# A GpSimd memset behind each gather in place of the landing waits, in an embedding and pairwise bilinear tower

### What is the reference?

```python
e = jnp.stack([tbl_0[ids[:, 0]], ..., tbl_39[ids[:, 39]]], axis=1)
p = inputs[:, rowidx]
q = inputs[:, colidx]
z = jnp.einsum('bie,fie,bif->bi', p, param, q)
h = jnp.concatenate([z, dense_ctx], axis=1)
h = jnp.maximum(h @ W_top1 + b_top1, 0.0)   # 796 -> 512
h = jnp.maximum(h @ W_top2 + b_top2, 0.0)   # 512 -> 256
y = h @ W_top3                              # 256 -> 1
```

### What does the change do?

Behind every gather, GpSimd writes zeros to a 128x128 f32 tile `pad` that nothing reads. Ahead of each such memset stands a wait for the memset before it. The wait for the landing of each half tile is gone. TensorE still waits for the landing of a whole tile ahead of its transposes.

```diff
+        pad = sb("pad", [P, P])
...
+        paced = sem("paced")
...
             pool.wait_ge(idx_in, 16)
+            paused = 0
             for tile in GATHERED:
...
                             out=rows[:, slot, t, E * f:E * f + E], out_offset=None, in_=tables[m * 2 + f],
                             in_offset=bass.IndirectOffsetOnAxis(ap=idx_now[:, c % 2, col:col + 1], axis=0),
                         ).then_inc(gathered[slot], 16)
-                    if c > 0 or m > 0 or f > 0:
-
-                        pool.wait_ge(gathered[slot], 16 * BT * (f + 1 + 2 * (use - 1)))
+
+                        if paused > 0:
+                            pool.wait_ge(paced, paused)
+                        nc.gpsimd.memset(pad[:, :], 0.0).then_inc(paced, 1)
+                        paused += 1
```

### What did one profiled run look like?

One profiled execution on the slowest core, in us unless ns is written; L12 is line 12 of the kernel. 1 busy time (PEld: TensorE's weight loads), 2 busy tenths in 40 slices (PEclk: granted clock), 3 DMA queues, 4 the chain that ended last, 5 costly groups with the idle time before them and its releaser, 6 DMA issues.

```text
span 1260.2 us, 23705 instructions
## 1 busy us (share of the span) xinstructions
PE 1226.7 (97%) x6064; PEld 481.3 (38%) x6064; DVE 1022.7 (81%) x1680; ACT 1018.3 (81%) x7945; POOL 578.1 (46%) x615
## 2 busy tenths in 40 slices
PE   6789999999999999999999999999999999999999
PEld 3233443333333443433344333333343333343333
DVE  5869999999887777789887788779889687788980
ACT  0059988777488989999958998899969898999981
POOL 5555555555555555555555545555325553000000
PEclk9989999999999999999999999999999999999999
DMA  6311422132221222222221222222222122111100
GB/s 173 95 47 45 144 72 71 45 95 64 72 70 50 70 69 54 64 72 62 72 68 49 73 68 72 50 65 73 55 60 72 46 71 66 50 30 49 44 2 0
DMA packets 33200, 80.88 MB, mean 64 GB/s; under 512 B 11772, under 2 KB 12284, under 8 KB 32936
## 3 DMA queue, kind: packets, MB, share of 16 engines
q1 hardware_dynamic: 12320, 57.17, 14.0%
q0 software_dynamic: 19456, 19.96, 7.8%
q10 hardware_dynamic: 1288, 2.24, 0.6%
HBM read 79.32 MB, written 0.01 MB: 63 GB/s over the span
## 4 chain that ended last, share of the span: by engine, by line
PE 78%; ACT 14%; POOL 3%; DMA 3%; issue 2%; DVE 0%; another core or an unknown queue 0%; ACTq 0%; POOLq 0%
PE ring L727 34%; PE z_ps L750 16%; PE ring L732 14%; ACT wide_prod L541 14%; PE ring L756 8%; POOL rows L481 3%; PE ring L701 2%; DMA rows<-tbl,idx_now 2%; PE ring L760 2%; ACT e_t L502 1%; PE ring L763 0%; DMA idx_now<-idx 0%; PE ring L708 0%; DVE prod L606 0%
## 5 line engine op out<-in xcount | busy, mean ns | idle before, releaser
L541 ACT ACTIVATE wide_prod<-wide_prod 128x64 f32<-128x64 f32 x3904 | 933.2, 243 | 36.4 <-DVE wide_prod L619 25.0
L481 POOL DMA_INDIRECT rows<-tbl,idx_now x608 | 577.3, 949 | 481.1 <-DMA rows<-tbl,idx_now 292.9
L541 ACT ACTIVATION_READ_ACCUMULATOR wide_prod<-wide_prod 128x1 f32 x3904 | 741.9, 190 | 9.5 <-issue 8.9
L606 DVE TENSOR_TENSOR prod<-ring,e_t 128x512 f32<-128x512 f32 x1008 | 629.5, 681 | 132.8 <-PE ring L727 85.0
L727 PE MATMUL ring<-e_t,w 64*128 64x512 f32 x2176 | 561.8, 609 | 5.3 <-ACT e_t L502 4.2
L619 DVE TENSOR_TENSOR wide_prod<-ring,rows 128x512 f32<-128x512 f32 x512 | 327.7, 681 | 43.3 <-PE ring L732 24.2
L727 PEld LDWEIGHTS ring<-e_t,w 64*128 64x128 f32 x2176 | 214.8, 187 | 295.1 <-issue 194.7
L732 PE MATMUL ring<-w,e_t 64*128 64x512 f32 x1024 | 290.1, 605 | 5.8 <-DVE wide_prod L619 3.1
L750 PE MATMUL z_ps<-prod,strip 128*32 128x512 f32 x2096 | 254.5, 600 | 0.0
L732 PEld LDWEIGHTS ring<-w,e_t 64*128 64x128 f32 x1024 | 107.6, 186 | 138.5 <-issue 83.2
L502 ACT ACTIVATE e_t<-ring 128x512 f32<-128x512 f32 x80 | 45.1, 591 | 106.4 <-PE ring L701 47.9
(11 more groups left out here) (23 smaller groups left out, 79.4 us busy)
## 6 DMA issues: line engine op xcount, KB each, us to landing
w<-weights SPq DMA_DIRECT2D x64, 768.0 KB
rows<-tbl,idx_now POOLq DMA_INDIRECT x608
w<-weights SPq DMA_DIRECT2D x4, 512.0 KB
z_t<-tbl SPq DMA_DIRECT2D x8, 224.0 KB
w<-w1z SPq DMA_DIRECT2D x1, 1792.0 KB
h<-hot_ids ACTq DMA_DIRECT2D x6, 256.0 KB
z_t<-hot_ids ACTq DMA_DIRECT2D x2, 256.0 KB
w<-w2p SPq DMA_DIRECT2D x1, 512.0 KB
```

Of the source, the lines that this page charges most:

```text
L481: nc.gpsimd.indirect_dma_start(out=rows[:, slot, t, E * f:E * f + E], out_offset=None, in_=tables[m * 2 + f], in_offset=bass.IndirectOffse ...
L541: last = nc.scalar.activation(products, products, ACT.Copy, accum_out=z_b[:, h, t, col:col + 1])
L606: nc.vector.tensor_tensor(dst[:, j, :], ring[:, bank, :], e_t[:, k, :], ALU.mult).then_inc(t_free, 1)
```

### How long did it take before?

| | |
|---|---|
| time, median of 3 runs | 1264.46 us (1262.85 to 1268.68) |
| the profiled execution's own time | 1261.96 us |
| its span | 1260.2 us |
| TensorE matmul busy | 1226.7 us (97%) |
| VectorE busy | 1022.7 us (81%) |
| ScalarE busy | 1018.3 us (81%) |
| GpSimd busy | 578.1 us (46%) |
| GpSimd waiting for gathers to land | 292.9 us, 142 times |
| mean granted TensorE clock | 0.996 |

### Faster or slower?

The edit cost 33.3% of the run time.

| | before | after |
|---|---|---|
| time, median of 10 runs each | 1262.52 us (1258.41 to 1268.68) | 1682.85 us (1679.12 to 1689.04) |
| span of the profiled execution | 1260.2 us | 1681.2 us |
| TensorE matmul busy | 1226.7 us | 1412.8 us |
| VectorE / ScalarE busy | 1022.7 / 1018.3 us | 1036.0 / 1062.0 us |
| mean granted TensorE clock | 0.996 | 0.875 |

The changed kernel takes 1.3327 times as long (95% interval 1.3296 to 1.3358). The 421 us more of span (1681.2 - 1260.2) are all on TensorE's row: it is busy 186 us more (1412.8 - 1226.7) and idle 235 us more (268.4 against 33.5). Its instructions are the same, 6064 matmuls; the longer busy time goes with the lower granted clock. The clock has two levels, 2.4 and 1.2 GHz, and in this trace it fell, for one, while TensorE stood idle: TensorE was idle from 73.5 to 80.7 us, and the granted clock went to the lower level at 77.4 us.

What follows compares the result with a forecast made beforehand. Gathers were taken to set the pace only at the start, TensorE the time in chunks 1 to 3. Of tile 3's earlier landing 6.5 us was kept: 1264.5 - 6.5 = 1258.0 us, range 1251 to 1271 us (8 in 10).

Steps and rivals of the forecast that it cites:

- The step that failed: In chunks 1 to 3 TensorE, not GpSimd's gathers, sets the time; gathers set the pace only at the start.
- an ordinary landing wait: In the steady pattern, GpSimd's wait costs about 1.7 us per four gathers, of which 0.3 us would be there anyway.
- The size of the pad: On GpSimd, 608 memsets of 0.2 us each; gather to gather 1.5 us, four gathers 6.0 us where they took 6.7 us.
- The gain at the start: Tile 3 lands 7 to 9 us sooner, TensorE can use at most 7.1 us, and 6.5 us is kept.
- the way to slower: Memset waits for its gather's descriptors: 2.0 us per pair, 608 make 1216 us, kernel some 1285 us; slower by over 0.5%: 0.19.

### Why was the prediction wrong?

**The main cause.** The landing waits were the brake on the gathers. Once GpSimd issues an indirect DMA more often than about every 1.5 us (slow at 1.42 us, almost well at 1.53 us), TensorE's semaphore increments are held back while it goes on, and VectorE starts late. In the changed kernel, with a gather every 1.34 us, VectorE waited 294.1 us for increments that nothing recorded explains, the longest 29.5 us, and TensorE then stood idle for VectorE and ran at a mean granted clock of 0.875. With a second pad behind each gather, and so one in 1.59 us, these waits were 0 and the kernel took 1231.64 us in place of 1682.85 us.

That the pace decides is shown by these runs. That increments are held is read from the traces: in one place seven of TensorE's came within 0.3 us, 26 us after the last matmul, and over the changed kernel 256 of 1768 came over 1 us late, against none of 1508 with two pads behind each gather. ScalarE's came late too (30 of 358, against none of 295), VectorE's never, so the hold isn't TensorE's alone; that TensorE's cost the time is read from VectorE's waits. What carries both the gathers' work and these increments, and at what rate it drains, is open: no kernel gathered fewer rows at a time. Every timed execution here also has its span and clock on record, so no run tells whether the hold occurs without recording.

**The step that failed.** The prediction took GpSimd as off the path after the start, since TensorE is almost always busy there, so that faster gathers could help or do nothing but not harm, and counted a landing wait only as lost time (1.7 us per four gathers, "the pad gives back most of what an ordinary landing wait cost"). The wait had a second work: it kept the pace at 1.6 us a gather. With the pads and the landing waits both in place the kernel took 1277.37 us beside 1274.63 us of the kernel before, and with neither 1788.35 us. So removing the waits alone costs 40%, and adding the pads alone costs 0.2%.

**The size of the pad.** The prediction had about 1.5 us from gather to gather, 0.94 + 0.2 + 0.3 with some hand-over. It was 1.34 us: the gap of 0.30 us ahead of a gather shrank to 0.17 us behind a memset, and there was no further hand-over. This small miss matters because of where the edge lies. Five pads behind every four gathers, 1.53 us a gather, took 1298.16 us, 1.8% more than before.

**The gain at the start.** The tile that starts the wide items was expected 7 to 9 us sooner, with 7.1 us of TensorE's wait for its landing to be had. That wait did vanish from the trace, and the last gather of that tile, the thirty-second of all, was issued at 49.9 us in place of 62.9 us, 13 us sooner. TensorE transposed the tile from 59.8 us on, in place of 65.4 us. But VectorE had held-back waits soon after: one of 17.0 us ended at 79.9 us and one of 16.9 us at 119.2 us. The gain was real and lost at once. Where the increments are not held, with two pads behind each gather, the same wait fell from 7.1 to 4.6 us.

**The range and the way to slower.** The one way to slower that was named, a memset that waits until a gather's descriptors are out, with 2.0 us for the two and 1285 us in all, did not happen: a memset began with the gather's end and took 0.22 us, at the start of the kernel up to 0.41 us. The harm lay on the other side, in gathers that came too fast, and the range of 1251 to 1271 us had no room for it. A first sign was in the trace of before: ScalarE had 9.0 us of waits for its transposed tiles that no recorded instruction ended, and 33 of TensorE's increments came 1 to 2.4 us late, with gathers in bursts of four at 1.25 us.

### What carries over to other kernels?

A wait on an engine that is far from busy may be the brake on a stream that others suffer from: before it goes, ask what rate the stream then takes and who shares its way. Where engines wait for each other and no recorded instruction ends the wait, look at when the semaphore updates arrived, and vary only the pace of the suspected stream. Here indirect DMAs evenly spaced at 1.6 us were better than bursts of four at the same mean, and a gather every 1.42 us or less cost 29 to 40%.

### What did the runs show of the hardware?

- A stream of 128-row indirect DMAs from GpSimd holds back TensorE's semaphore increments ruinously when it is faster than a limit between one per 1.53 and one per 1.42 us. The step is steep: 1.326 times the time of before at 1.42 us, 1.018 at 1.53 us.
- In the changed kernel 256 of 1768 recorded increments of TensorE and 30 of 358 of ScalarE came over 1 us late, and none of VectorE's 1454. VectorE's instructions kept their length too: a 128x512 product took 682 ns, against 681 ns before.
- The landings of the gathers weren't late with it: TensorE never waited for one in the changed kernel, and the last DMA packet of a gather ended 1.2 us after the gather's row in the median, as before the change (packets counted off in order, 32 to a gather).
- The same mean pace is worth more when it is even: 1231.64 us with a gather every 1.59 us, against 1259.74 us with four at 1.25 us and a landing wait, ratio 0.9769 (0.9730 to 0.9809). TensorE's busy time fell from 1226.7 to 1203.2 us at the same instructions. The kernel before has short holds (33 increments of TensorE over 1 us late, at most 2.4 us) and the evenly paced one has none; that they are what it loses is likely but was only argued.
- A pad of 128x128 f32 took 0.22 us, five chained ones 1.27 us, and GpSimd's gap ahead of a gather was 0.16 us behind a memset and 0.30 us behind another gather.
